# Attention scores issued two steps ahead of the context matmuls instead of one, in two PSUM buffers

## The diff under test

The scores of step n+2 are issued in front of the context of step n, where before they were those of step n+1. Two score steps are issued ahead of the first context instead of one. The two PSUM buffers, the three P buffers, the waits inside the functions, and the programs of all other engines are as before. The wait of `pe_scores(n + 2)` asks for the exponential of n, which is the one that `pe_context(n)` of the same step asks for.

```diff
@@ pe_program
     for _ in pe_projections(t, S, M, 0):
         pass
     pe_scores(t, S, M, 0)
+    pe_scores(t, S, M, 1)
     for s in range(SLOTS):
         proj = pe_projections(t, S, M, s + 1) if s + 1 < SLOTS else iter(())
         spent = 0
         for i in range(STEPS):
             n = s * STEPS + i
-            if n + 1 < SLOTS * STEPS:
-                pe_scores(t, S, M, n + 1)
+            if n + 2 < SLOTS * STEPS:
+                pe_scores(t, S, M, n + 2)
             while spent < STEP_UNITS * (i + 1):
                 cost = next(proj, None)
                 if cost is None:
```

## The computation

```python
def _L0_attn_ref(query, key, value, Wqkv, Wproj, bproj):
    b, sq, h = query.shape            # (2, 2048, 2048) in name; 4096 positions in fact
    nh, hn = (NH, HN)                 # 16 heads of 128
    norm = 1.0 / jnp.sqrt(hn)
    mixed = x @ Wqkv.T                # q, k, v of each head
    ...
    attn = jnp.einsum('gqd,gkd->gqk', q, k) * norm
    attn = jax.nn.softmax(attn, axis=-1)
    ctx = jnp.einsum('gqk,gkd->gqd', attn, v)
    ...
    out = ctx @ Wproj.T + bproj
```

## Baseline

| | |
|---|---|
| median of 3 runs | 4273.65 us |
| profiled execution, its own time | 4271.61 us |
| its span (slowest core, core 2; others from 4261.4) | 4270.0 us |
| TensorE busy | 4096.9 us, 96% |
| ScalarE busy | 1441.3 us, 34% |
| mean granted TensorE clock | 0.991 |
| 900 to 1200 us (a slot with projections): TensorE, ScalarE busy | 297.53, 179.05 of 300 us |
| 2060 to 2110 us (the last slot): TensorE, ScalarE busy, share of DMA | 39.70, 39.88 of 50 us, 0.11 |
| recorded waits of TensorE, 1990 to 2145 us: on ScalarE's exponential, on VectorE's context evacuation | 23.4, 6.8 us |

### One profiled run, no edit

The page is one execution under the profiler, slowest core; times in us unless marked ns, Lnnn a source line. Parts: engine busy times, 40 slices in busy tenths (PEclk is TensorE's granted clock), DMA queues, the critical chain, the costliest instruction groups (busy, mean ns, idle before and its releaser), DMA issues.

```text
span 4270.0 us, 67177 instructions; the slowest of 8 cores (4261.4 to 4270.0 us)
## 1 busy us (share of the span) xinstructions
PE 4096.9 (96%) x26992; PEld 2317.2 (54%) x27392; DVE 925.9 (22%) x1351; ACT 1441.3 (34%) x1666; POOL 285.7 (7%) x419
## 2 busy tenths in 40 slices
PE   5899999999999999999799999999999999999995
PEld 2466667666666666666455444444444444444442
DVE  5112222232222322222034201012100300031103
ACT  0155555555555555556833200000000000000000
POOL 1100000000000000000023100000000000000001
PEclk9999999999999999999999999999999999999997
DMA  9945546455554645556356545447444644455332
GB/s 192 196 100 123 128 108 143 107 115 134 114 123 109 137 115 128 120 121 119 79 194 227 184 176 194 159 146 256 149 158 153 229 170 158 153 183 197 138 130 93
DMA packets 196189, 635.67 MB, mean 149 GB/s; under 512 B 49200, under 2 KB 79920, under 8 KB 158768
## 3 DMA queue, kind: packets, MB, share of 16 engines
q1 hardware_dynamic: 144576, 447.79, 30.6%
q0 software_dynamic: 51312, 183.55, 22.3%
HBM read 660.67 MB, written 119.54 MB: 183 GB/s over the span
## 4 chain that ended last, share of the span: by engine, by line
PE 93%; DMA 3%; ACT 1%; issue 1%; DVE 1%; POOL 0%; another core or an unknown queue 0%; ACTq 0%; DVEq 0%; POOLq 0%
PE pJ L289 15%; PE pC L320 11%; PE pJ L275 10%; PE pS L304 9%; PE pS L392 7%; PE pS L396 7%; PE pS L415 7%; PE pS L353 5%; PE pJ L396 4%; PE pC L392 4%; PE pC L396 4%; PE pJ L392 4%; PE pC L415 4%; PE pJ L415 4%; DMA x<-xc 2%; ACT P L487 1%
## 5 line engine op out<-in xcount | busy, mean ns | idle before, releaser
L487 ACT ACTIVATE P<-pS 128x1024 bf16<-128x1024 f32 x1024 | 1041.3, 1023 | 740.6 <-PE pS L304 727.9
L289 PE MATMUL pJ<-x,wq 128*128 128x512 bf16 x2983 | 764.0, 384 | 74.9 <-DMA ident_bf<-ident 40.0
L320 PE MATMUL pC<-V,P 128*128 128x129 bf16 x8192 | 633.7, 220 | 30.5 <-ACT P L487 23.4
L320 PEld LDWEIGHTS pC<-V,P 128*128 128x128 bf16 x8192 | 542.0, 97 | 214.2 <-issue 84.5
L304 PE MATMUL pS<-Q,K 128*128 128x512 bf16 x1827 | 561.4, 379 | 10.9
L289 PEld LDWEIGHTS pJ<-x,wq 128*128 128x128 bf16 x3072 | 302.2, 99 | 434.2 <-issue 89.8
L275 PE MATMUL pJ<-wq,x 128*128 128x256 bf16 x4096 | 514.8, 273 | 0.4
L275 PEld LDWEIGHTS pJ<-wq,x 128*128 128x128 bf16 x4096 | 400.8, 98 | 134.8
L595 DVE RECIPROCAL rcp<-pC 128x4 f32<-128x4 f32 x64 | 11.7, 183 | 1517.0 <-PE pC L320 1517.0
L392 PE MATMUL pS<-h1T,wgu 128*128 128x512 bf16 x1408 | 318.3, 379 | 0.1
L396 PE MATMUL pS<-h1T,wgu 128*128 128x512 bf16 x1408 | 318.3, 379 | 0.0
(11 more groups left out here) (69 smaller groups left out, 2750.9 us busy)
## 6 DMA issues: line engine op xcount, KB each, us to landing
wgu<-wgu_scr SPq DMA_DIRECT2D x176, 1024.0 KB, 5.8
x<-xc POOLq DMA_DIRECT2D x256, 512.0 KB, 11.1
wd<-wdn_scr SPq DMA_DIRECT2D x176, 512.0 KB, 3.3
wgu_scr<-bits SPq DMA_DIRECT2D x44, 1024.0 KB, 8.5
wdn_scr<-bits SPq DMA_DIRECT2D x44, 512.0 KB, 4.7
xr<-xrows SPq DMA_DIRECT2D x16, 1024.0 KB, 6.2
h_scr<-h1f SPq DMA_DIRECT2D x16, 1024.0 KB, 4.7
res<-h_scr POOLq DMA_DIRECT2D x16, 1024.0 KB, 7.8
```

Of the source, the lines that this page charges most:

```text
L289: mm = t.matmul(out, M.wq[:, pair, part, hc, h * 128:(h + 1) * 128], x[:, hc, :], start=(hc == 0), stop=(hc == HC - 1))
L320: mm = t.matmul(M.pC[:, o:o + 129], M.P[n % 3][:, h * 512 + qt * 128:h * 512 + (qt + 1) * 128], M.V[s % 2][:, 2 * p + h, l, :], start=(p = ...
L487: a.activation(out=M.P[n % 3][:], in_=M.pS[n % 2][:], func=AF.Exp, bias=0.0, scale=NORM).then_inc(S.exp_done, 1)
```

## Measured

Faster: a run takes 0.52% less time than it did.

| | before | after |
|---|---|---|
| time of the fastest run, us | 4270.59 | 4248.43 |
| ratio of the times (95% interval) | 1 | 0.9948 (0.9927 to 0.9969) |
| profiled execution: its own time, us | 4271.61 | 4252.23 |
| spans of the 8 cores, us | 4261.4 to 4270.0 | 4238.3 to 4250.7 |
| recorded waits of TensorE on the exponential, all attention, us | 23.4 | 1.5 |

The median over all five runs (4514.15 us) says nothing of the change: in three of them the cores of one die ran at a lower granted clock, so the ratio is taken from undisturbed runs. The kernel is 0.5% faster, 22 us by the ratio (0.0052 x 4273.65), where 25 us were forecast. That is 4251 us on the scale of the 4273.65, while the fastest run took 4248.43 us; the forecast was 4249.

A forecast was written before the change was run, and what follows sets the result against it. TensorE was taken to bound the kernel, except in the last slot, bound by a TensorE-ScalarE loop. Between 27 us (loop) and 23.4 us (waits), 25 came off 4273.65: 4249 us, 8 in 10 between 4238 and 4264.

The forecast's parts named there:

- The loop: Last slot: moving the context's 0.43 us out cuts two steps from 2.36 to 1.93 us, 27 us over 128 steps.
- the recorded waits: Last slot: TensorE's recorded waits on the exponential come to 23.4 us, set beside the 27 us from the loop.
- The group ends: Last slot: 6.8 us of waits behind the context evacuations stay or are half hidden.
- The first seven slots: Head slots with projections: TensorE is full and no matmul is added or removed, so no change expected.
- The strongest case against it: First seven slots: exponentials behind evacuations come some 0.2 us late at 280 steps, costing 56 us, so 4305 us; held unlikely.
- The output projection and all behind it: After the last slot: these stages start earlier and keep their length, as the output weights have arrived by 2060 to 2110.

## Looking back

### Why the prediction was right

The kernel became 0.5% faster (ratio 0.9948, interval 0.9927 to 0.9969), 22 us where 25 were forecast; its fastest run took 4248 us, and the forecast was 4249. The main cause: in the last head slot, which has no projection matmuls to fill TensorE, the context matmuls stood between the end of an exponential and the scores that feed the exponential after next. With those scores issued ahead of the context, two steps take 1.91 us in place of 2.37, and the slot 132.7 us in place of 159.0. A kernel that goes two steps ahead in this slot alone has the whole gain (slot 132.8 us, ratio 0.9947); one that does so in the other seven alone has none (ratio 1.0004, last slot 159.0 us).

**The loop and its size.** The forecast read the loop off the timeline as 2.36 us for two steps, took the context's 0.43 us out and expected 1.93. The trace shows 1.91, and the loop that is left adds up to it within 0.01: 1.02 us of exponential, 0.11 to the scores' weight load, 0.03 to their first matmul (0.06 before, behind a context), 0.59 of scores and 0.15 to the next exponential. The forecast multiplied 0.21 us a step by 128 steps to 27 us; the slot lost 26.3. That these two are so close is in part luck: 64 pairs at 0.46 us are 29 us, and about 3 of them were given back at the group ends, which the forecast took to stay as they were. That the context stands in the loop before and outside it after was tested by leaving out half of it in this slot (four of eight matmuls a step): one step ahead this takes 14.3 us from the slot (the pair goes from 2.37 to 2.14 us), two steps ahead it leaves the pair at 1.91 us.

**What the recorded waits said.** TensorE's waits on the exponential came to 23.4 us before, and are 0.6 us in the same slot after. They fell by 22.8 us and understate the gain by 3.5: for each pair of steps 0.40 us of waiting is recorded, and the pair became 0.46 shorter. Records of matmuls overlap (two scores that start 0.21 us apart take 0.59 together), so a recorded idle time can begin late, while the distance between starts counts all. The forecast had both figures, 27 us from the loop and 23.4 from the waits, and took 25 between them without a reason of its own.

**The group ends.** The waits behind VectorE's emptying of the context buffer were forecast to stay or be half hidden, and as recorded they stay: 6.8 us before, 6.5 after. In distances between starts of exponentials they grew. A usual group of 16 steps took 19.33 us before, 0.4 over eight pairs of 2.37, and takes 16.12 after, 0.8 over eight pairs of 1.91. At each of the seven group ends inside the slot one distance is now 1.74 to 2.16 us (1.81 as a rule) where 0.96 is usual, some 6 us in all where it was 3. They are now the largest hole.

**The first seven slots.** Forecast: nothing. Measured: 1.4 us more (1766.8 to 1768.2), and the same 1768.2 with the change in these slots alone. This small term was missing in the sum: the forecast said that no matmul is added, which is true of the kernel, but one score step moved from the last slot into these. It costs 0.43 us here (two matmuls) and gave the last slot nothing, as TensorE does not bound it, and the scores of step 2 wait 0.9 us for the first exponential, which nothing covers. TensorE is full in the rest of these slots, so scores that are ready sooner buy nothing: ScalarE's waits there for scores fell from 697 to 297 us, and 432 us of waits for the projections that it has to copy out came in.

**The strongest case against it,** exponentials that come late at the top of a step because an evacuation stands in front of them, was held unlikely with about 0.4 us of slack by the order of the instructions. In the records of the first seven slots, past the start, the smallest distance from the end of an exponential to the weight load of the scores that wait for it is 0.60 us; where the wait truly binds, in the last slot, it is 0.11. So 0.48 us of slack was the least, near the 0.4 that was read off the order, and no such wait is recorded.

**The sum.** 26.3 gained less 1.4 lost is 24.9 us on the stretches of one core, against the 25 that was taken off. The mechanism and its size were right, but a match to a tenth is luck: the pair gained more than was forecast, the group ends and the start cost more, and the 25 was a choice between two figures. The ratio gives 22 us with an interval of 13 to 31, so the 3 us between 22 and 25 can't be told from noise. The output projection and all behind it kept their length (2122.6 and 2121.3 us), as was forecast from the transfers of its weights being over before it starts. In both kernels its first matmul waits 1.7 us for ScalarE's copy of the transposed context, and no wait for a transfer is recorded there.

**The edges of the slot.** From the first exponential of the slot to its last the starts lie 155.3 us apart before and 130.9 after, which is 24.3 of the 26.3 us. The other 2.0 lie at the slot's start, where its first exponential starts 2.7 us ahead of the last projection matmul in place of 0.7. That is no gain of its own: the exponential behind it comes only 3.5 us later, and with two steps ahead in the last slot alone there is neither the head start nor the hole, and the slot takes the same 132.8 us. From the last exponential to the output projection it is 4.4 us in both kernels.

### What to carry to other kernels

Where two engines pass tiles back and forth through two buffers, write down the loop from the end of one tile's work to its next and see what else stands in it in program order. Work that only consumes a finished tile belongs behind the instruction that feeds the other engine, even with no buffer added, as the feeding instruction and the consumer wait for the same event. Look for such a gain only in the stretch where neither engine is full: here that is one slot of eight, and the 400 us of ScalarE's waits that vanished ahead of exponentials in the others came back ahead of copies, worth nothing. Before adding a third buffer, compare the loop left over (1.91 us for two steps) with the busier engine's own pace (1.84 us): under 5 us were left in it here (an estimate, 0.035 x 128; no run tried a third buffer), and some 6 in the group ends.

### What the runs showed of the hardware

An exponential has a record of 1.02 us, but back to back on ScalarE a second starts 0.92 us behind the first. A rate computed from mean durations would have put ScalarE's floor at 131 us for 128 steps, where 118 is right, and so the gain 0.06 us a step too low (1.02 less 0.96). The Trainium skill, Perfetto Trace Analysis, section "DVE / Act Engine Instruction", says that a record ends when the write has been acknowledged, while the next instruction may start fetching once the first has finished executing; the overlap of 0.10 us agrees with this.

Handing over between the engines cost the same with one and with two steps ahead: 0.11 us from an exponential's end to the weight load that waits for it, and about 0.15 us from the recorded end of the scores to the exponential (2062.05 plus 0.59 to 2062.79 in the timeline of the kernel before). That is 0.26 us of the 1.91 for two steps, and it stayed when the order of the instructions changed.
